# Mixture-of-experts output: rows scattered with an add into the output, instead of through three planes in memory

## What was changed

- The three planes, their zeroing (3 MB written) and the final loads and adds are gone. x2 is stored to the output as soon as it exists.
- Every pick's weight is brought into slot order by 16 small matmuls (in three bf16 parts), and each tile is scaled by its slots' weights as it is copied to the row buffer.
- The scaled rows are added into the output by scatters that accumulate. Tile 2 of each pair goes as two scatters, one for each expert, so a pair has 6 scatters instead of 5; GpSimd waits until the scatters of one expert have landed before it issues those of the next.
- In GpSimd's order the next pair's five gathers now stand behind the lower half of tile 2 and ahead of the other scatters of the pair before; they stood behind all of them.
- The load of the second expert's weights waits for the first three gathers; it waited for the sums of the attention.

```diff
@@ SyncE
-            sp.wait_ge(zeroed, 1)
-            for k in range(PLANES):
-                sp.dma_start(picks_dram[k * T:(k + 1) * T].rearrange("(b s) d -> s b d", s=S),
-                             zeros[:].unsqueeze(1).broadcast_to([P, B, DM])
-                             ).then_inc(picks_zeroed, 16)
...
-            sp.wait_ge(summed, HALVES * H)
+            sp.wait_ge(x2_kept, B // 2)
+            sp.dma_start(out.rearrange("b s d -> s b d"), x_sb[:]).then_inc(x2_stored, 16)
+            for t in range(3):
+                sp.wait_ge(first_rows[t], 16)
             load_weights(0, 1)
...
-            sp.wait_ge(scattered, 16 * EARLY)
-            for q in range(ENDS):
-                for k in range(TOP_K):
-                    load_picks(k, q, picks_loaded[q])
-            sp.wait_ge(last_scattered, 16 * (TILES + 1 - EARLY))
-            for q in range(ENDS):
-                load_picks(TOP_K, q, last_loaded[q])
-            for q in range(ENDS):
-                part = slice(q * EB, (q + 1) * EB)
-                sp.wait_ge(result_ready, EB * (q + 1))
-                sp.dma_start(out[part].rearrange("b s d -> s b d"), xn_sb[:, part, :]).then_inc(stored, 16)
-            sp.wait_ge(stored, 16 * ENDS)
@@ GpSimd
+            def scatter(g, t, targets, slots=P, count=None):
                 pool.wait_ge(row_ready, count or TPP * g + t + 1)
                 nc.gpsimd.indirect_dma_start(
-                    picks_dram, bass.IndirectOffsetOnAxis(ap=targets, axis=0), rows[0:slots, t, :], None,
-                    bounds_check=last_pick, oob_is_err=False).then_inc(done, 16)
+                    out_rows, bass.IndirectOffsetOnAxis(ap=targets, axis=0), rows[0:slots, t, :], None,
+                    bounds_check=last_token, oob_is_err=False, compute_op=ALU.add).then_inc(scattered, 16)
+
+            def whole(g, t, count=None):
+                scatter(g, t, target_row[:, TPP * g + t:TPP * g + t + 1], count=count)
+            def middle_low(g):
+                scatter(g, 2, target_row[0:P // 2, TPP * g + 2:TPP * g + 3], slots=P // 2)
+            def middle_high(g, count=None):
+                scatter(g, 2, high_targets[:, g:g + 1], count=count)
+            def settled(scatters):
+                pool.wait_ge(scattered, 16 * scatters)
...
             for g in range(PAIRS):
                 if g > 0:
-                    for t in range(2, TPP):
-                        scatter(g - 1, t)
+                    middle_low(g - 1)
                 if g < PAIRS - 1:
                     pool.wait_ge(in_turned, HALVES * (2 * g + 2))
                     gather(g + 1, range(TPP))
-                for t in range(2):
-                    scatter(g, t)
+                if g > 0:
+                    settled(SPP * (g - 1) + 3)
+                    middle_high(g - 1)
+                    whole(g - 1, 3)
+                    whole(g - 1, 4)
+                    settled(SPP * g)
+                else:
+                    pool.wait_ge(x2_stored, 16)
+                whole(g, 0)
+                whole(g, 1)
+            middle_low(PAIRS - 1)
+            settled(SPP * (PAIRS - 1) + 3)
+            middle_high(PAIRS - 1, count=EARLY + 1)
             for t in range(3, TPP):
-                scatter(PAIRS - 1, t, count=EARLY + t - 1, done=last_scattered)
+                whole(PAIRS - 1, t, count=EARLY + t - 1)
+            settled(SPP * PAIRS)
@@ TensorE
+            def place_weights():
+                pe.wait_ge(weights_marked, 1)
+                for r in range(NR):
+                    last = pe.matmul(weight_bank[:, 0:WEIGHT_PARTS * TILES], col_hot[:, r, :],
+                                     tile_weights[:, r].rearrange("p w t -> p (w t)"),
+                                     start=(r == 0), stop=(r == NR - 1))
+                last.then_inc(weights_placed, 1)
+
             def first_inputs():
                 for t in range(3):
+                    if t == 2:
+                        place_weights()
                     pe.wait_ge(first_rows[t], 16)
@@ VectorE
             def row_tile(g, t, part=slice(0, P), alone=False):
                 dve.wait_ge(out_turned, TPP * g + t + (2 if alone else 1))
                 if t == 0:
-                    wait_for(dve, scattered, 16 * TPP * g)
-                nc.vector.tensor_copy(rows[part, t, :], row_bank(t, alone)[part, 0:DM]).then_inc(row_ready, 1)
+                    wait_for(dve, scattered, 16 * SPP * g)
+                nc.vector.tensor_scalar(rows[part, t, :], row_bank(t, alone)[part, 0:DM],
+                                        slot_weight[part, bass.ds(TPP * g + t, 1)], None, ALU.mult).then_inc(row_ready, 1)
...
-            dve.wait_ge(x2_kept, B // 2)
-            for q in range(ENDS):
-                batches = range(q * EB, (q + 1) * EB)
-                dve.wait_ge(picks_loaded[q], 16 * TOP_K)
-                for b in batches:
-                    add_pick(0, b, weight[:, b, 0:1], x_sb, first_added)
-                for b in batches:
-                    dve.wait_ge(first_added, b + 1)
-                    add_pick(1, b, weight[:, b, 1:2], x_sb, second_added)
-            for q in range(ENDS):
-                dve.wait_ge(last_loaded[q], 16)
-                for b in range(q * EB, (q + 1) * EB):
-                    dve.wait_ge(second_added, b + 1)
-                    add_pick(TOP_K, b, last_weight[:, b:b + 1], xn_sb, result_ready)
```

More of the change, by code:

```diff
@@ L59, in build_gated_block @@
     tokens_dram = nc.dram_tensor("tokens_dram", (T, DM), F32, kind="Internal").ap()
-    PLANES = TOP_K + 1
     EARLY = TPP * (PAIRS - 1) + 3
-    picks_dram = nc.dram_tensor("picks_dram", (PLANES * T, DM), F32, kind="Internal").ap()
+    SPP = TPP + 1
+    WEIGHT_PARTS = 3
     with ExitStack() as stack:
@@ L128, in build_gated_block @@
         weight = sb("weight", [P, B, TOP_K])
-        last_parts = sb("last_parts", [P, B, TOP_K])
-        last_weight = sb("last_weight", [P, B])
+        weight_left = sb("weight_left", [P, 2, NR])
+        weight_parts = sb("weight_parts", [P, NR, WEIGHT_PARTS], BF16)
+        tile_weights = sb("tile_weights", [P, NR, WEIGHT_PARTS, TILES], BF16)
+        slot_weight = sb("slot_weight", [P, TILES])
+        slot_sum = sb("slot_sum", [P, TILES])
         tile_hot = sb("tile_hot", [P, NR, TILES])
@@ L137, in build_gated_block @@
         source_row = sb("source_row", [P, TILES], U32)
-        half_targets = sb("half_targets", [P, 1], U32)
+        high_targets = sb("high_targets", [P, PAIRS], U32)
         target_row = sb("target_row", [P, TILES], U32)
@@ L162, in build_gated_block @@
         rows = kv_space[:, 0:TPP * DM].rearrange("p (t d) -> p t d", t=TPP)
-        zeros = sb("zeros", [P, DM])
-        picks = [ctx_sb[:]] + [t[:].rearrange("p k b c -> p (k b c)").rearrange("p (b d) -> p b d", b=B)
-                               for t in (attnT, ctxT)]
         bank = [ps(f"bank{i}", [P, 512]) for i in range(8)]
@@ L173, in build_gated_block @@
         pos_bank = bank[1]
+        weight_bank = bank[4]
         up_bank = bank[0:2]
@@ L264, in build_gated_block @@
         scattered = sem("scattered")
[L265 to L274, removed]
+        weights_marked = sem("weights_marked")
+        weights_placed = sem("weights_placed")
+        weights_known = sem("weights_known")
+        x2_stored = sem("x2_stored")
         in_bank = [turn_in, back_bank]
@@ L367, in _ @@
                     load_weights(g, a)
-            def load_picks(k, q, semaphore):
-                part = slice(q * EB, (q + 1) * EB)
-                src = picks_dram[k * T:(k + 1) * T].rearrange("(b s) d -> s b d", s=S)
-                sp.dma_start(picks[k][:, part, :], src[:, part, :]).then_inc(semaphore, 16)
-            sp.wait_ge(scattered, 16 * EARLY)
-            for q in range(ENDS):
-                for k in range(TOP_K):
-                    load_picks(k, q, picks_loaded[q])
-            sp.wait_ge(last_scattered, 16 * (TILES + 1 - EARLY))
-            for q in range(ENDS):
-                load_picks(TOP_K, q, last_loaded[q])
-            for q in range(ENDS):
-                part = slice(q * EB, (q + 1) * EB)
-                sp.wait_ge(result_ready, EB * (q + 1))
-                sp.dma_start(out[part].rearrange("b s d -> s b d"), xn_sb[:, part, :]).then_inc(stored, 16)
-            sp.wait_ge(stored, 16 * ENDS)
         @block.gpsimd
@@ L407, in _ @@
             nc.gpsimd.memset(ones_f, 1.0).then_inc(consts_made, 1)
-            nc.gpsimd.memset(zeros[:], 0.0).then_inc(zeroed, 1)
             def make_kv(j, first):
@@ L459, in _ @@
             last_token = nc.gpsimd.to_reg(T - 1)
-            last_pick = nc.gpsimd.to_reg(PLANES * T - 1)
             def gather(g, tiles):
@@ L469, in gather @@
                         ).then_inc(gather_b if t >= 3 else first_rows[t] if g == 0 else gather_a, 16)
-            def scatter(g, t, slots=P, targets=None, count=None, done=scattered):
+            out_rows = out.rearrange("b s d -> (b s) d")
```

(69 more changed lines are left out.)

## What the kernel has to compute

```python
x = x + jnp.tanh(g_xattn[0]) * xattn(ctx, ctx, layernorm(x), ssm_kernel, D, 8)      # "x2"
# ffn on layernorm(x2), T = 1024 tokens, capacity = 320 slots for each expert
gates = jax.nn.softmax(x_flat @ gating_w, axis=-1)
topk_w, topk_idx = jax.lax.top_k(gates, 2)
norm_w = topk_w / (jnp.sum(topk_w, axis=-1, keepdims=True) + 1e-08)
position = ...                        # place of the pick in its expert's queue
valid = position < capacity
buf = buf.at[flat_e, pos_scatter].set(x_flat[flat_t], mode='drop')
h = jnp.maximum(jnp.einsum('ecd,edh->ech', buf, w1) + b1[:, None, :], 0.0)          # 256 -> 1024
out_e = jnp.einsum('ech,ehd->ecd', h, w2) + b2[:, None, :]                          # 1024 -> 256
gathered = out_e[flat_e, pos_gather]
w_eff = jnp.where(valid, flat_w, 0.0)
out_flat = jnp.zeros_like(x_flat).at[flat_t].add(gathered * w_eff[:, None])
x = x + jnp.tanh(g_ffn[0]) * out_flat
```

## Baseline

| what | value |
|---|---|
| median of 3 runs | 236.9 us |
| the profiled execution's own time | 238.21 us |
| its span | 236.5 us |
| PE busy | 188.0 us (79%) |
| DVE busy | 179.7 us (76%) |
| ACT busy | 112.1 us (47%) |
| POOL busy | 107.2 us (45%) |
| mean granted TensorE clock | 0.907 of full speed |
| bytes moved by DMA | 34.38 MB |

### One profiled run, no edit

The page is one execution under the profiler, slowest core; times in us unless marked ns, Lnnn a source line. Parts: engine busy times, 40 slices in busy tenths (PEclk is TensorE's granted clock), DMA queues, the critical chain, the costliest instruction groups (busy, mean ns, idle before and its releaser), DMA issues.

```text
span 236.5 us, 4099 instructions
## 1 busy us (share of the span) xinstructions
PE 188.0 (79%) x1223; PEld 178.0 (75%) x1223; DVE 179.7 (76%) x437; ACT 112.1 (47%) x250; POOL 107.2 (45%) x137
## 2 busy tenths in 40 slices
PE   0899786979990411899999999999999999999300
PEld 0698665779990200799999999999999999999200
DVE  1908998988968880289697797996988969865774
ACT  2077343534845100285673865837648568332000
POOL 3379999999138354045030067500576003131400
PEclk9999999999985555599999999999999999999855
DMA  5543221239922948503651905909149101001967
GB/s 173 189 97 51 51 50 32 56 71 379 384 89 99 331 141 244 185 25 89 227 170 22 337 35 166 348 9 328 60 105 367 52 0 36 14 25 35 305 191 249
DMA packets 26177, 34.38 MB, mean 145 GB/s; under 512 B 2364, under 2 KB 22960, under 8 KB 26160
## 3 DMA queue, kind: packets, MB, share of 16 engines
q1 hardware_dynamic: 24208, 29.46, 38.7%
q0 software_dynamic: 1952, 4.72, 6.5%
HBM read 26.81 MB, written 7.95 MB: 147 GB/s over the span
## 4 chain that ended last, share of the span: by engine, by line
PE 69%; DMA 9%; POOL 8%; issue 5%; DVE 5%; SPq 1%; POOLq 1%; ACT 0%; DVEq 0%; ACTq 0%
PE bank L680 8%; PE bank L683 8%; PE bank L686 8%; PE bank L701 8%; PE bank L699 8%; PE bank L700 8%; PE bank L573 7%; POOL kv_space L424 4%; DMA ctx_sb<-in_ctx 3%; DMA ctxT<-tokens_dram,source_row 3%; PE bank L527 2%; PE bank L643 2%; POOL w_raw L424 2%; PE bank L719 2%; PE bank L616 2%
## 5 line engine op out<-in xcount | busy, mean ns | idle before, releaser
L475 POOL DMA_INDIRECT picks_dram<-kv_space,target_row x20 | 22.5, 1124 | 69.7 <-DVE kv_space L1095 68.4
L812 ACT ACTIVATE hid<-bank,biasT 128x320 f32<-128x320 f32 x64 | 33.8, 529 | 40.5 <-PE bank L686 40.4
L680 PE MATMUL bank<-in_hi,w_hi 128*128 128x320 f32 x128 | 42.5, 332 | 0.4 <-ACT in_hi L807 0.4
L683 PE MATMUL bank<-in_lo,w_hi 128*128 128x320 f32 x128 | 40.4, 315 | 0.0
L686 PE MATMUL bank<-in_hi,w_lo 128*128 128x320 f32 x128 | 40.2, 314 | 0.0
L701 PE MATMUL bank<-hid_hi,w_lo 128*128 128x320 f32 x128 | 39.6, 309 | 0.0
L699 PE MATMUL bank<-hid_hi,w_hi 128*128 128x320 f32 x128 | 39.6, 309 | 0.0
L700 PE MATMUL bank<-hid_lo,w_hi 128*128 128x320 f32 x128 | 39.5, 309 | 0.0
L1086 DVE CAST hid_hi<-hid 128x320 fp32r<-128x320 f32 x64 | 23.2, 362 | 20.3 <-ACT hid L812 20.0
L800 ACT CAST w_hi<-w_raw 128x512 fp32r<-128x512 f32 x64 | 36.0, 618 | 0.0
L1088 DVE TENSOR_TENSOR hid_lo<-hid,hid_hi 128x320 fp32r<-128x320 f32 x64 | 31.5, 493 | 2.2
(11 more groups left out here) (130 smaller groups left out, 322.2 us busy)
## 6 DMA issues: line engine op xcount, KB each, us to landing
w_raw<-in_L_ffn_w SPq DMA_DIRECT2D x16, 1024.0 KB, 6.9
picks_dram<-zeros SPq DMA_DIRECT2D x3, 1024.0 KB, 11.7
toep<-padded_kernels SPq DMA_DIRECT2D x16, 128.0 KB, 2.9
x_sb<-in_x SPq DMA_DIRECT2D x2, 512.0 KB, 4.1
ctx_sb<-in_ctx SPq DMA_DIRECT2D x2, 512.0 KB, 7.2
tokens_dram<-xn_sb SPq DMA_DIRECT2D x2, 512.0 KB, 3.2
ctx_sb<-picks_dram SPq DMA_DIRECT2D x4, 256.0 KB, 4.5
attnT<-picks_dram SPq DMA_DIRECT2D x4, 256.0 KB, 5.3
```

The lines of the kernel that those rows point to most:

```text
L680: pe.matmul(bankc, hi, in_hi[a][:, k, :], start=(k == 0), stop=False)
L683: pe.matmul(bankc, hi, in_lo[a][:, k, :], start=False, stop=False)
L812: nc.scalar.activation(hid[c % 2][:], up_bank[c % 2][:, 0:CAP], ACT.Relu, bias=biasT[:, bass.ds(CH * n + c, 1)]).then_inc(hid_ready, 1)
```

## Forecast, written ahead of the run

Bounds: the gathers starting the expert stage, TensorE's unbroken matmuls to 219.58 us, and a data-movement tail. 236.9 - 6.3 (tail) - 3.5 (front) + 1 (late weights) + 3 (waits) = 231.1 us; predicted 231.0, range 227.0 to 236.0.

## On the chip

Change in run time: +4.3%.

The changed kernel takes 247.97 us (median of 4 runs, 245.89 to 248.86) against 237.12 us for the kernel before in the same series: a ratio of 1.0429, 95% interval 1.0343 to 1.0515. It is slower. The profiled execution took 247.71 us, its span is 245.9 us.

What follows compares the result with a forecast made beforehand.

Steps and rivals of the forecast that it cites:

- The wait of VectorE: Pairs 1 and 2: the row copy waits for the last upper scatter, VectorE stalling about 5 us each; hardly in pair 3.
- TensorE runs about two chunks behind, 3.6 us of slack, so 1.5 us a pair: Expert stage: TensorE's lag behind VectorE's splits hides most of the stall; 3 us charged in all.
- The tail: After the last scatter: third plane's load, add and store vanish; about 6.3 us gained, allowing for slower landing and the end.
- The front: Start of expert stage: third gather freed from the second expert's weights, 3.5 us gained; late weights give back perhaps 1.
- The rival that was named: Accumulating scatters land after about 9 us, VectorE stalls, TensorE loses about 13, tail gives 3: about 244 us; slower 0.09.

## Afterwards

### Why the prediction was wrong

**The main cause is the changed order on GpSimd together with the single row buffer.** The next pair's gathers now stand ahead of the upper scatters of the pair before (upper half of tile 2, tiles 3 and 4). The last scatter of pair 0 then lands at 150.6 us, 6.8 us after VectorE is ready to copy pair 1's tile 0 into the same buffer. That cost 7.9 and 9.0 us in pairs 1 and 2, 16.9 in all, against gains of 4.3 in front and 3.2 at the end. With the gathers put back behind the scatters the changed kernel took 233.9 us; with a second row buffer and the new order it took 231.1 us; with the new order alone, the kernel before took 250.1 us. The adds, the early output and the weight arithmetic are in the kernel of 233.9 us too, so by themselves they do not make it slower than before. The adds have a price all the same: with plain scatters in their place the changed kernel took 242.8 us, some 5 less, and was still slower than the kernel before.

**The wait of VectorE, forecast at about 5 us: right in kind, somewhat low, and in part by luck.** It was 6.9 us. The forecast let the last scatter land 5 to 7 us after the copy was ready (153 to 155 against 147.93) and took the low end. It left about 1.2 us for the issue of a scatter, where one with the add took 1.6. The landing was luck: the forecast allowed 5.8 us from the issue (3.26 of a plain scatter and 2.5 for the add), and 5.8 came, but from what runs beside the scatters at their new place, the next expert's 2 MB of weights, issued at 140.03 us. Before the change the last of these scatters was issued at 140.16 us and that load only at 144.43. With the two loads cut to a corner the same scatter landed 3.7 us after its issue instead of 5.8, the wait was 4.8 us, and the time 244.9 us. The Trainium skill, page DMA: Bandwidth & Descriptors, section "Queues, rings and completion order", says that a DMA engine takes turns between the queues it has work for, a packet at a time. The traces fit that, though they do not show the single turns: a scatter and a load on different queues overlap, and the scatter takes 1.6 times as long (5.8 instead of 3.7 us).

**"TensorE runs about two chunks behind, 3.6 us of slack, so 1.5 us a pair": this is the step that failed.** The forecast charged 3 us for the waits of both pairs; they cost 16.9, of which 12.7 were TensorE standing still and 4.2 the clock behind it. Whatever slack the splits for the matmuls have, the row copy has hardly any. TensorE turns tile after tile back into one PSUM bank, and turning tile 1 (`back(g, 1)`) waits for `row_ready` of tile 0, so one chunk later TensorE waits for the very copy that stands still. The changed kernel's waits show it: VectorE 6.9 us for the scatter, TensorE 6.4 us for VectorE. Half a microsecond of the wait was hidden, not 3.6. `wait_for(pe, row_ready, ...)` stood in the code; the forecast looked at the splits and not at this wait.

**The clock was left out.** After each hole the granted clock was 0.50 while TensorE was at work again, for 3 us and 5.3 us: 1.5 and 2.7 us lost. With the order alone changed TensorE's waits were 4.0 us and cost 6.5 and 6.6 us. With the gathers put back behind the scatters, waits of 1.5 us left the clock at 1.00 and cost 1.7 us a pair. The Trainium skill, page TensorE: Matmul & The Clock Gate, part "The HAM clock gate", calls the half rate the state at rest, which work releases; the rows agree, 0.50 in the idle stretch from 147.7 to 151.3 us, 0.50 for 3 us of work and then 0.86 to 1.00 from 154 us on.

**The tail, forecast at 6.3 us gained, gave 3.2.** The plane's load, sums and store did vanish. The landing was even shorter than allowed: 3.7 us from the issue with the add, where 5.8 was allowed, 2.4 without the add. But the last scatter is issued 5.0 us after the first of the last copies, where it was 3.3: two issues with the add, 1.56 us each, stand ahead of it and cost 1.1 us more than plain ones, and the first of the three goes out 0.6 us later. And the span ends 4.0 us after the last landing, where 0.5 was allowed. 6.3 + 2.1 - 1.7 - 3.5 = 3.2. With the last wait moved from GpSimd to SyncE it ended 2.0 us after the landing.

**The front, forecast at 3.5 gained less 1, gave 4.3 in this trace.** The gather on the chain takes 2.84 us where one took 7.19 before, and no wait for the late weights shows among TensorE's waits. This term is not firm to a microsecond: in the kernels that share the changed front, the first row copy made in pair 1 (tile 2 of pair 0) stands between 129.9 and 132.4 us, and in the two kernels with the old front at 133.9 and 135.3. Between the means that is 3.2 us, so the net 2.5 that was forecast fits.

**The rival that was named came near in number, for another reason.** It had a scatter land after 9 us because of its add, VectorE stall some 9 us in pairs 1 and 2 and 4 in pair 3, TensorE lose about 13 us, the tail give 3, and the time reach about 244. TensorE did stand still for 12.7 us and the tail gave 3.2, but the stalls were 6.9 us, there was none in pair 3, and the add was not their cause. Alone, the add costs 1.3 us of landing (3.7 against 2.4); beside the load none (5.8 with, 5.9 without). Scattering without the add took 242.8 us and kept waits of 5.6 and 5.1 us.

**A match by coincidence.** The kernel with two row buffers, which has no such waits, took 231.1 us, the very sum of the forecast. That sum has 3 us of waits in it; without them it is 228.1, and the 3 us missing are the tail's.

### What to carry to other kernels

When an issue queue is reordered, look up for each moved transfer who waits for its landing and what else is on the DMA engines at the new place; here gathers that TensorE needed later passed in front of scatters that freed a buffer (in the kernel with two row buffers the last gather landed by 147.9 us and its rows' turn came from 151.6). Follow a stalled copy through every wait of the engine behind it, PSUM banks too, before granting slack. And price a hole on TensorE at more than its length: 4 us cost 6.5, 6.3 to 6.4 us cost 7.9 to 9.0, 1.5 us cost 1.7. The clock's part (2.5, 1.5 and 2.7, nothing) did not grow evenly with the hole.

### What the runs showed of the hardware

- An accumulating scatter of 128 rows of 1 KB: 1.56 us of GpSimd's issue instead of about 1.0, and 3.7 us from issue to landing instead of 2.4, with nothing else on the way. Over the kernel the gathers and scatters made 4160 packets instead of 1952 for the same bytes.
- Beside 2 MB of weights from another queue, at the same place, both kinds landed 5.8 to 5.9 us after the issue; the add no longer showed. Over the other kernels with a load beside it the last scatter took 5.8 (with the add, two buffers), 6.3 (without, new order alone) and 7.1 us (with the add, gathers behind the scatters, the load issued 1.2 us after the scatter). With the load all but gone it took 3.7.
- When GpSimd waited for the last landing, the span ended 4.0 us later; when SyncE waited, 2.0 us later.
